# Zeros of the slot rows: 24 transfers inside the front's loop in place of two large ones near its end

**Profile.** How to read it: one execution, slowest core, us unless ns; L and a number is a source line. 1 busy time by engine, 2 the same in 40 slices (tenths; PEclk the granted TensorE clock), 3 DMA queues, 4 the chain that set the end, 5 groups by cost and what they waited for, 6 DMA issues and landing times.

```text
span 662.8 us, 16691 instructions
## 1 busy us (share of the span) xinstructions
PE 422.2 (64%) x5533; PEld 307.6 (46%) x5533; DVE 338.5 (51%) x1273; ACT 250.7 (38%) x743; POOL 368.9 (56%) x578
## 2 busy tenths in 40 slices
PE   3899999999987036513999689930077743876000
PEld 3788888888875012102676567620044311333000
DVE  2568888888885037995443264411054231754232
ACT  0425445444442010001677357720067821674000
POOL 2234544544541114777760477776777777772773
PEclk9899999999997555555999779985589965999555
DMA  7113244344369759725895558779978734886332
GB/s 207 45 38 92 82 128 134 94 126 134 98 231 415 273 139 223 202 77 150 251 292 171 166 175 247 226 255 416 381 232 274 253 99 158 270 285 221 105 93 59
DMA packets 58840, 124.55 MB, mean 188 GB/s; under 512 B 12999, under 2 KB 30965, under 8 KB 56533
## 3 DMA queue, kind: packets, MB, share of 16 engines
q1 hardware_dynamic: 46325, 88.43, 42.7%
q0 software_dynamic: 10880, 22.30, 11.2%
q10 hardware_dynamic: 1568, 12.98, 4.8%
HBM read 71.74 MB, written 51.94 MB: 187 GB/s over the span
## 4 chain that ended last, share of the span: by engine, by line
POOL 18%; issue 15%; DMA 13%; PE 13%; ACT 4%; DVE 4%; SPq 1%; ACTq 1%; POOLq 1%; DVEq 0%
POOL xs L1140 9%; POOL G L1145 9%; PE PB L625 8%; DMA m<-W 5%; PE PB L607 4%; DMA G<-ys,IDX 3%; DMA zs<-ROOM 2%; ACT ROOM L746 1%; ACT XBT L738 1%; ACT X L341 1%; DMA ROOM<-xs 1%; ACTq L328 1%; ACT W L341 0%; ACT G L341 0%; DMA G<-zs,IDX 0%
## 5 line engine op out<-in xcount | busy, mean ns | idle before, releaser
L607 PE MATMUL PB<-CST,ROOM 128*96 128x128 f32 (+1 forms) x396 | 76.1, 307 | 83.4 <-issue 45.8
L625 PE MATMUL PB<-W,XBT 96*32 96x128 f32 (+1 forms) x2080 | 99.1, 323 | 35.5 <-ACT XBT L738 22.2
L607 PEld LDWEIGHTS PB<-CST,ROOM 128*96 128x96 f32 (+1 forms) x396 | 42.5, 140 | 118.7 <-issue 97.8
L1145 POOL DMA_INDIRECT G<-ys,IDX x68 | 69.1, 1016 | 47.2 <-DMA ys<-ROOM 26.8
L1140 POOL DMA_INDIRECT xs<-X,IDX x68 | 68.8, 1012 | 33.6 <-issue 32.1
L625 PEld LDWEIGHTS PB<-W,XBT 96*32 96x32 f32 (+1 forms) x2080 | 56.7, 115 | 64.2 <-ACT XBT L738 32.2
L1145 POOL DMA_INDIRECT G<-zs,IDX x68 | 68.2, 1003 | 32.3 <-issue 31.7
L1140 POOL DMA_INDIRECT xs<-HSTG,IDX x68 | 67.8, 997 | 23.2 <-issue 19.8
L746 ACT COPY ROOM<-PB 128x256 f32<-128x256 f32 (+1 forms) x132 | 56.2, 426 | 63.7 <-PE PB L625 58.0
L738 ACT COPY XBT<-PB 96x512 f32<-96x512 f32 (+1 forms) x132 | 63.2, 479 | 36.7 <-PE PB L607 34.5
L1097 POOL TENSOR_TENSOR W<-W 119x1 f32<-119x1 f32 x38 | 8.6, 226 | 96.4 <-DVE W L880 81.8
(11 more groups left out here) (162 smaller groups left out, 830.4 us busy)
## 6 DMA issues: line engine op xcount, KB each, us to landing
ROOM<-xs SPq DMA_DIRECT2D x33, 384.0 KB
zs<-ROOM SPq DMA_DIRECT2D x33, 384.0 KB
W<-rknow SPq DMA_DIRECT2D x4, 3072.0 KB, 25.7
ys<-ROOM SPq DMA_DIRECT2D x33, 256.0 KB
ROOM<-xs SPq DMA_DIRECT2D x33, 256.0 KB
W<-xt SPq DMA_DIRECT2D x19, 357.0 KB, 3.5
xs<-G ACTq DMA_DIRECT2D x1, 6528.0 KB, 21.1
W<-fknow SPq DMA_DIRECT2D x16, 384.0 KB, 4.0
```

What stands on the lines that cost most here:

```text
L607: last = tr(PB[g % 2][0:st.m, t * 128:(t + 1) * 128], XB[:, c % NX, at:at + st.m], ID)
L625: last = mm(PB[2 + n % 4][b * BS:(b + 1) * BS, g * st.n:(g + 1) * st.n], XBT[0:st.m, n % 2, col:col + BS], w[:, at:at + st.n], start=(cc = ...
L1145: pool.indirect_dma_start(out=G[:, t % 3, k, 0:cols], out_offset=None, in_=src, in_offset=bass.IndirectOffsetOnAxis(ap=IDX[:, t, q, k:k + ...
```

**Timings so far.**

| what | before |
|---|---|
| time, median of 3 (lowest to highest) | 666.79 us (666.17 to 667.36) |
| the profiled execution: its own time / its span | 664.69 us / 662.8 us |
| zero transfer of segment 0 (xs<-G): size, issue to landing | 6528 KB, 21.1 us |
| zero transfer of segment 1 (xs<-G): size, issue to landing | 6144 KB, 40.0 us |
| DMA busy share and rate, 150 to 170 us | 0.41, 119 GB/s |
| DMA busy share and rate, 170 to 190 us | 0.37, 102 GB/s |
| DMA busy share and rate, 200 to 210 us | 1.02, 416 GB/s |
| DMA busy share and rate, 210 to 220 us | 1.01, 418 GB/s |
| PE busy of 20 us, 170 to 190 us / of 10 us, 220 to 230 us | 20.00 us / 0.00 us |

**Task.**

```python
h = h + attention(layernorm(h))                     # linear attention, 12 heads
x = layernorm(h)
w_fk, w_rk = top4(softmax(logits_fk)), top4(softmax(logits_rk))   # weights renormalized
hid = sum over the 4 chosen n of w_fk[n] * (x @ f_know[n])        # f_know (128, 192, 128)
out = sum over the 4 chosen n of w_rk[n] * (hid @ r_know[n])      # r_know (128, 128, 192)
return h + out
```

**Change tried.** The number of parts in which a segment's slot rows are zeroed goes from 6 pieces for each partition in one transfer to 12 separate transfers. They are issued by ScalarE at the end of its work in each of the twelve steps of the loop, one for each segment, at an address that depends on the step. The waits for the zeros count all 24, and the zeroed stretch of G is half as long.

```diff
+ZPARTS = 12
...
-        ZERO = GF[:, 0:max(ROWS) * D // 128 // 6]
+        ZERO = GF[:, 0:max(ROWS) * D // 128 // ZPARTS]
...
-                if isinstance(i, int) and i == NT - 1:
+                if not isinstance(i, int):
+                    apart(act)
                     act.wait_ge(S["zero_set"], 1)
                     for t, n in zip(xs_d, ROWS):
-                        words = n * D // 128 // 6
-                        act.dma_start(t.rearrange("r d -> (r d)").rearrange("(p a c) -> p a c", p=128, a=6),
-                                      ZERO[:, 0:words].rearrange("p (a c) -> p a c", a=1).broadcast_to([128, 6, words])).then_inc(S["zeroed"], 16)
+                        words = n * D // 128 // ZPARTS
+                        part = t.rearrange("r d -> (r d)").rearrange("(q p c) -> q p c", q=ZPARTS, p=128)[ds(i - 6, 1)]
+                        act.dma_start(part.rearrange("a p c -> (a p) c"), ZERO[:, 0:words]).then_inc(S["zeroed"], 16)
...
-            act.wait_ge(S["zeroed"], 16 * NS)
+            act.wait_ge(S["zeroed"], 16 * ZPARTS * NS)
...
-            dve.wait_ge(S["zeroed"], 16 * NS)
+            dve.wait_ge(S["zeroed"], 16 * ZPARTS * NS)
...
-            pool.wait_ge(S["zeroed"], 16 * NS)
+            pool.wait_ge(S["zeroed"], 16 * ZPARTS * NS)
```

**Outcome.** Run time went down by 2.6%.

The kernel after takes 649.51 us (median; 647.20 to 650.93), against 666.79 us. The ratio is 0.9738, with a 95% interval of 0.9708 to 0.9767, so 15.5 to 19.5 us less. A later comparison of the same two kernels, in more runs, gave 650.66 against 665.73 us, ratio 0.9779 (0.9749 to 0.9808). The profiled execution of after took 647.20 us, with a span of 645.4 us.

What follows compares the result with a forecast made beforehand. The prediction took the front's end to be bound by transfers, with small stores late behind the zeros. It summed 666.8 - 16.8 (stall) - 1 (mask round trips) + 1 (loop issues) = 650 us, 8 times in 10 between 645 and 656 us.

Steps and rivals of the forecast that it cites:

- What bound the front: Near the front's end, two zero transfers hold all DMA engines from about 190 to 230 us; small mask stores land late.
- The stall: VectorE's stops of 14.7 us at line 845 and 2.1 us at line 913, 16.8 us together, were to go.
- The mask round trips at the very end: End of the front's chain: little more to gain there, put at 1 us.
- The cost in the loop: Two added ScalarE issues per step, 0.6 us each, just hidden by 1.3 us slack; 0.1 us a step allowed, about 1 us.
- The engines' room in the loop: Twelve steps of about 9.8 us: 1,056 KB more each, some 2.6 us, leaving the DMA engines about two thirds busy.
- All behind the front only moves earlier: The stretch behind the front follows the ranks, so it was only to start earlier; no term of its own.
- The way to slower: Long issues or held-up loads cost each loop step over 1.4 us; at 2 us, 674 us; slower by over 0.2%: 0.04.

**Why the prediction was right, and where its terms were off.**

**What bound the front: right.** The forecast was that near its end the front waits for small stores that land late behind the two large zero transfers. The main cause of the measured gain is that this wait is gone: from the copy of a tile's logits to the write of the normalized tokens (x2) behind it, it took VectorE 16.22 us before (215.17 to 231.39 us) and 0.87 us after. Moving the same two large transfers ahead of the loop, in pieces as large as before, made the end of the front as short as after the change (36.59 against 36.82 us), but put 17.3 us into two loop steps (664.99 us in all). Cutting them into pieces of half the size in the same place left the time as it was (668.00 us): the mask stores landed as late as before, and the wait on VectorE was replaced by a hold-up of 7.42 us in ScalarE's issue. So it was the place and length of the burst, not the number or size of the pieces. One reading was too wide: the zeros were said to hold the DMA engines at 416 to 418 GB/s from about 190 to 230 us. The engines were full up to about 222 us; from 220 to 230 us their mean share was 0.73 at 253 GB/s, and only the last bytes landed at about 231 us. The Trainium skill says in "DMA: Bandwidth & Descriptors", section "Issuing engines are not separate DMA queues", that transfers started by ScalarE and by SyncE run on the same 16 DMA engines and interleave; this trace agrees, with a 59.5 KB mask store in SyncE's queue that took 18.92 us while the zeros ran in ScalarE's.

**Why the burst cost what it did.** SyncE issues in order and waits for the mask stores, and the staging buffers are double. Before, the store that had to free a buffer of x2 was issued only at 217.58 us, behind the mask store of 18.92 us, and VectorE could write that buffer at 231.39 us. With one of the two large transfers left in place the engines were full until about 210 us and a mask store took 11.43 us, yet nearly nothing was lost (650.75 us). So the buffers covered the first half of the burst, and the gain came from the part that lasted on, to about 231 us.

**The sum: 650 us forecast, 649.51 us measured.** The terms were less exact than their sum, so the close agreement is in part luck; a second comparison of the same two kernels gave 15.1 us less where 16.8 us were forecast. From step 18's logits to the ranks, the front went from 55.51 us (189.58 to 245.09 us) to 36.82 us (189.18 to 226.00 us), 18.69 us less:

- The stall was put at 16.8 us, as two waits of VectorE (14.7 and 2.1 us) added up. It was worth 15.35 us (16.22 less 0.87): the 2.1 us ended at 215.83 us, and VectorE would have waited for the logits copied until 215.54 us in any case, so adding them was wrong.
- The mask round trips at the very end were put at 1 us. From the last mask to the ranks it took 6.41 us before (238.68 to 245.09 us) and 3.56 us after (222.44 to 226.00 us): 2.85 us. This is the term that was mis-sized most. SyncE came out of the burst behind its work, with a 384 KB load (issued at 232.77 us) and one more mask round trip to get through; freed of the burst, it was not behind.
- What the old place cost on ScalarE was missing. The two large issues took 1.29 us in step 18, ahead of a copy that PE needs: PE waited 1.68 us there before and 0.56 us after. Up to the stalled x2 write 0.67 us of it remained; the work between that write and the last mask took 0.18 us more after. Together: 15.35 + 2.85 + 0.67 - 0.18 = 18.69 us.

**The cost in the loop: right in size.** Forecast were 1.2 us for the two issues of a step, just hidden, and about 1 us in all. From step 5 to step 18 the front took 127.44 us before (62.14 to 189.58 us) and 128.20 us after (60.98 to 189.18 us), 0.76 us more; 1.15 us more in a second profile. In eleven steps the two issues take 0.84 to 0.90 us, and 0.20 to 0.51 us are left between the copy behind them and the matmuls that need it. In the first step with zeros they took 1.38 us, and that step was 0.27 us longer; in the second profile they took 1.84 us there, PE waited 0.54 us, and the step was 0.73 us longer. So the loss was not an even 0.1 us a step: more than half of it fell on the first two steps. With a single transfer in each step the loop took 127.44 us, nothing more than before.

**The engines' room in the loop: right.** Two thirds busy was the forecast, 0.68 and 0.63 the measurement. The patches land in 4.2 us instead of 3.5 us, with a step of slack.

**"All behind the front only moves earlier": not settled.** The ranks began 19.1 us earlier but the span is only 17.4 us shorter: the stretch behind them took 417.7 us before and 419.4 us after. In the six other profiles (after's is one of them) it took between 419.4 and 423.3 us, also where the ranks came late (244.34 us, with smaller pieces), so the early start was not shown to be the reason. Nor are all of the 19.1 us the change's: 1.16 us lay ahead of the loop (step 5 at 62.14 us before and 60.98 us after), where only the zeroed stretch of G differs, and other profiles with the same shorter stretch reached step 5 at up to 63.21 us. What the change did to the front is 18.69 - 0.76 = 17.93 us, 1.1 us more than the 16.8 us forecast, and the stretch behind it was 1.7 us longer.

**The way to slower: not taken, but near.** The danger named was a loss of over 1.4 us in each loop step, 2 us in its example, if the issues took too long. With two transfers a step the loss was 0.76 us in all twelve. With four transfers a step the danger came true, at 4.2 us a step and 703.70 us in all: ScalarE was held up to 2.7 us in the second pair and PE idled 20.2 us behind it. In five of the twelve steps the granted clock fell to its lower level (1.2 instead of 2.4 GHz) for a part of the step, and these took 15.4 to 17.5 us against 11.4 to 12.7 us for the others. That second cost was in no term of the forecast.

**What to carry to other kernels.**

A bulk write nobody waits for can still set the end, when small stores that somebody does wait for are issued while it runs; look at what an in-order queue does during it, and put the bulk where the DMA share is low, in portions that are over before the next small transfer is needed. In this case the cost had a threshold: a burst that the buffers covered was nearly free (6,144 KB, about 1 us), and one of twice that size cost some 17 us. In a loop where PE is always busy, count the issuing engine's time to the next result that PE needs: two issues fitted, with 0.20 to 0.51 us to spare in eleven of twelve steps, and four cost 50 us, more than half of it at the lower clock that followed PE's idles.

**What the runs showed of the hardware.**

- An issue can hold the issuing engine for long. Two transfers of 6 pieces a partition took ScalarE 1.29 us to issue, the same bytes in 12 pieces a partition 7.42 us. A single transfer of 12 pieces a partition took only 0.60 us, so it was the second one that was held. In the loop a pair of 1 piece a partition took 0.84 to 0.90 us in eleven of twelve steps, and a second pair right behind it 1.8 to 2.7 us. What sets the length of the hold was not tested.
- A small transfer's time behind a burst is not its share of the bandwidth. A store of 59.5 KB took 18.92 us and, with the burst ahead of the loop, a read of 96 KB took 21.7 us. The Trainium skill says in "DMA: Bandwidth & Descriptors", section "Queues, rings and completion order", that each DMA engine takes turns between the queues that have work, a packet at a time. That turns were taken doesn't mean that a small store is let through early: it landed after ten times the 1.83 us that it took without the burst. How long one turn was, no run here shows.
- Short idles of PE were sometimes followed by a lower granted clock: with four transfers a step, 2.23 us of idle came ahead of a matmul group that took 3.38 us instead of 1.80 us. It was so in five of twelve steps; in others an idle of 2.02 or 2.61 us was followed by the full 1.80 us.
